# Loading order and layout of x, and per-matrix waits of TensorE, in an eight-core recurrent attention and expert kernel

## The diff under test

On the host, x is stored with the token's place in its tile first, so that each half of x is one run of 2 KB per partition in memory instead of four runs of 512 bytes. `vec` (mix vectors and biases, 23.5 KB) moves from SyncE's queue to ScalarE's, and the late modulation weights (256 KB) from ScalarE's queue to SyncE's, behind the second half of x. TensorE's one wait for four (then seven) mixed matrices before tile 0's projections becomes one wait for each matrix.

```diff
         @block.sync
         def _(sp):
-            x_by_tile = x_d.rearrange("(t p) d -> p t d", p=N)
-            sp.dma_start(x_tok[:, 0:PRE, :], x_by_tile[:, 0:PRE, :]).then_inc(ev("x_loaded"), 16)
-            sp.dma_start(vec[:, :], vec_d[:, :]).then_inc(ev("w_loaded"), 16)
+            sp.dma_start(x_tok[:, 0:PRE, :], x_d[:, 0:PRE, :]).then_inc(ev("x_loaded"), 16)
             sp.dma_start(w_in[:, 0:4, :], w_d[:, 0:4, :]).then_inc(ev("w_loaded"), 16)
             sp.dma_start(w_in[:, 4:8, :], w_d[:, 4:8, :]).then_inc(ev("w_rest_loaded"), 16)
-            sp.dma_start(x_tok[:, PRE:, :], x_by_tile[:, PRE:, :]).then_inc(ev("x_own_loaded"), 16)
+            sp.dma_start(x_tok[:, PRE:, :], x_d[:, PRE:, :]).then_inc(ev("x_own_loaded"), 16)
+            sp.dma_start(wmod[:, 256:768], wmod_d[:, 256:768]).then_inc(ev("mod_rest_loaded"), 16)
...
                     m = PROJ.index(what)
+                    if t == 0:
+                        pe.wait_ge(ev("w_shifted"), m + 1)
+                        pe.wait_ge(ev("w_mixed"), m + 1)
                     mm(ps_proj(t, m), w_prev[:, m, :], prev, stop=False)
...
                 if step == "pe_front":
                     pe.wait_ge(ev("h1_ready"), t + 1)
-                    if t == 0:
-                        pe.wait_ge(ev("w_mixed"), 4)
-                        pe.wait_ge(ev("w_shifted"), 4)
...
                 if step == "pe_late":
                     pe.wait_ge(ev("h1_ready"), t + 1)
-                    if t == 0:
-                        pe.wait_ge(ev("w_mixed"), 7)
-                        pe.wait_ge(ev("w_shifted"), 7)
...
         @block.scalar
         def _(act):
             act.dma_start(cond[:, :], cond_d[:, :]).then_inc(ev("cond_loaded"), 16)
+            act.dma_start(vec[:, :], vec_d[:, :]).then_inc(ev("w_loaded"), 16)
             act.dma_start(wmod[:, 0:256], wmod_d[:, 0:256]).then_inc(ev("mod_loaded"), 16)
-            act.dma_start(wmod[:, 256:768], wmod_d[:, 256:768]).then_inc(ev("mod_rest_loaded"), 16)
...
-        mine["x"] = np.concatenate([x[b, :HALF], x[b, half * HALF:(half + 1) * HALF]])
+        mine["x"] = np.concatenate([x[b, :HALF], x[b, half * HALF:(half + 1) * HALF]]).reshape(TILES, N, D).transpose(1, 0, 2)
```

## The computation

```python
mod = silu(c) @ wmod                      # six vectors of 128: sa, ca, ga, sb, cb, gb
h = layernorm(x) * (1 + ca) + sa          # x: 4 x 1024 x 128
prev = shift(h, 1)                        # token t-1, zero at t = 0
proj(mix, W) = (h + (prev - h) * mix) @ W.T          # for r, w, k, v, a, b, g
# 16 heads of 8: a recurrence over the 1024 tokens
S = S * exp(w_t) + (S a_t) b_t^T + v_t k_t^T;  o_t = S r_t
x = x + ga * ((groupnorm(o) * g) @ W_o.T + b_o)
h = layernorm(x) * (1 + cb) + sb
x = x + gb * (shared expert(h) + top-2 of 8 experts(h))
```

## Where the time went without the edit

| what | value |
|---|---|
| median of 3 runs | 206.11 us (204.6 to 206.35) |
| the profiled execution's own time | 204.88 us |
| its span on the slowest core (core 0) | 203.0 us |
| spans of the 8 cores | 199.0 to 203.0 us |
| PE, PEld, DVE, ACT, POOL busy | 93%, 85%, 73%, 54%, 54% |
| PE in the chain that ended last | 38% of the span |
| load of half of x, 256 KB, issue to landing (core 0) | 5.4 us |
| load of half of the projection weights, 256 KB | 7.1 us |
| load of the late modulation weights, 256 KB | 7.3 us |

### One profiled run, no edit

The page is one execution under the profiler, slowest core; times in us unless marked ns, Lnnn a source line. Parts: engine busy times, 40 slices in busy tenths (PEclk is TensorE's granted clock), DMA queues, the critical chain, the costliest instruction groups (busy, mean ns, idle before and its releaser), DMA issues. The chain is left out here.

```text
span 203.0 us, 4758 instructions; the slowest of 8 cores (199.0 to 203.0 us)
## 1 busy us (share of the span) xinstructions
PE 188.4 (93%) x1396; PEld 172.5 (85%) x1396; DVE 148.0 (73%) x616; ACT 109.5 (54%) x313; POOL 109.0 (54%) x213
## 2 busy tenths in 40 slices
PE   2888999999989999999699999999998998999993
PEld 2688787998789898788577898999998998899993
DVE  7536476357999998999798999799949985716123
ACT  4398838345034243110001456896599778987661
POOL 5014799999999999997899829309000000000000
PEclk9999999999999999999999999999999999999999
DMA  5779946675447067098046306350520000000001
GB/s 122 205 256 309 298 139 145 173 187 157 107 129 174 15 169 144 6 255 159 3 129 189 98 0 161 103 155 0 146 65 0 5 0 0 16 0 2 3 0 39
DMA packets 21817, 21.63 MB, mean 107 GB/s; under 512 B 2720, under 2 KB 21152, under 8 KB 21536
## 3 DMA queue, kind: packets, MB, share of 16 engines
q1 hardware_dynamic: 16176, 17.27, 32.0%
q10 hardware_dynamic: 5616, 4.07, 8.3%
HBM read 6.39 MB, written 0.26 MB: 33 GB/s over the span
## 5 line engine op out<-in xcount | busy, mean ns | idle before, releaser
L932 ACT ACTIVATE late<-bank,vec 128x128 f32<-128x128 f32 x144 | 40.6, 374 | 7.4 <-PE bank L623 7.3
L623 PE MATMUL bank<-w,late 128*128 128x128 f32 x288 | 37.2, 278 | 0.1
L623 PE MATMUL bank<-late,w 128*128 128x128 f32 x288 | 36.1, 276 | 0.6 <-DVE x_tok L1384 0.6
L623 PE MATMUL bank<-ones_hd,ident 128*128 128x256 f32 x120 | 32.2, 402 | 3.8 <-POOL center L958 3.8
L623 PEld LDWEIGHTS bank<-w,late 128*128 128x128 f32 x288 | 34.5, 192 | 1.3 <-ACT late L932 0.7
L623 PEld LDWEIGHTS bank<-late,w 128*128 128x128 f32 x288 | 34.0, 192 | 0.8 <-DVE x_tok L1384 0.8
L1273 DVE TENSOR_REDUCE bank<-terms 128x8 f32<-128x72 f32 x128 | 29.6, 231 | 2.7
L1266 DVE TENSOR_TENSOR terms<-bank,moves 128x64 f32<-128x64 f32 x128 | 27.9, 218 | 4.5 <-DMA moves<-send 2.2
L623 PEld LDWEIGHTS bank<-ones_hd,ident 128*128 128x128 f32 x120 | 23.0, 202 | 6.9 <-POOL center L958 3.8
L623 PE MATMUL bank<-mul,ones_hd 128*128 128x128 f32 (+2 forms) x72 | 23.9, 427 | 1.2 <-DVE terms_kq L1195 0.7
L562 POOL TENSOR_TENSOR m_terms<-send,ops 128x1024 f32<-128x1024 f32 x8 | 19.1, 2382 | 10.8 <-DMA ops<-send 9.8
(11 more groups left out here) (171 smaller groups left out, 321.6 us busy)
## 6 DMA issues: line engine op xcount, KB each, us to landing
ops<-send SPq DMA_DIRECT2D x48, 128.0 KB, 2.9
w<-in_w SPq DMA_DIRECT2D x2, 2304.0 KB, 13.9
moves<-send SPq DMA_DIRECT2D x28, 128.0 KB, 2.6
ops<-send ACTq DMA_DIRECT2D x16, 128.0 KB, 3.5
moves<-send SPq DMA_DIRECT2D x16, 64.0 KB, 2.2
moves<-send ACTq DMA_DIRECT2D x16, 64.0 KB, 2.5
x_tok<-in_x SPq DMA_DIRECT2D x2, 256.0 KB, 5.4
late<-in_w SPq DMA_DIRECT2D x2, 256.0 KB, 7.1
```

The costliest lines, as they stand in the source:

```text
L623: return pe.matmul(out, lhs_t, rhs, start=start, stop=stop)
L932: act.activation(hid[n_ % 2][:, m, :], ps_ffn[n_ % 3][:, m * N:(m + 1) * N], ACT.Silu, bias=vec[:, BE1 + part * HB + m:BE1 + part * HB + m ...
```

## Expected

The prediction took the kernel's start to be bound by the load of the projection weights, with TensorE busy for 93% of the span. It summed 206.11 - 1.6 - 0.3 = 204.2 us, with a range of 202.4 to 206.0 us.

## On the chip

Change in run time: +0.7%.

| | before | changed |
|---|---|---|
| median of the comparison, 19 runs each | 205.64 us | 206.47 us |
| ratio to before, 95% interval | | 1.007 (1.0043 to 1.0096) |
| the profiled execution's own time | 204.88 us | 206.0 us |
| its span on the slowest core | 203.0 us (core 0) | 204.1 us (core 2) |
| spans of the 8 cores | 199.0 to 203.0 us | 200.3 to 204.1 us |

The change made the kernel slower by 0.7% in this comparison.

A forecast was written before the change was run, and what follows sets the result against it.

The forecast's parts named there:

- the gain of 1.9 us: Whole forecast gain from 206.11 to 204.2 us: 1.6 us at core 0's start plus 0.3 us from cores starting early.
- the start is bound by the projection weights: Start of core 0: ScalarE idle for 2.69 us until the first projection weights landed; 256 KB and vec leave their way.
- core 0 could gain 1.6 us: Mixing on core 0 could start at 7.3 us, as on core 3, instead of 8.92, and not much sooner.
- a further 0.3 us: End of kernel: core 3 ends 4.0 us before core 0, others that start early end later; part of the surplus counted.
- the separate waits add little: TensorE before core 0's first projection: h, ending at 10.55 us, would hold it to the same moment as the mixed matrix.
- the late modulation weights, moved behind x, would not stall TensorE: After the start: these weights land later, but TensorE uses them only at 12.82 us, so no stall expected.
- The other side: Loads share bandwidth and land no sooner; modulation weights, now last, hold TensorE before tile 1 about a microsecond: 207.1 us.

## Looking back

### Why the prediction was wrong

The prediction was 204.2 us, with a range of 202.4 to 206.0 and 0.06 for slower by over 1%; the kernel took 206.47 us, 0.7% slower than before, outside the range. Of the 206.11 us that it started from, 0.47 us was the sample of three runs (19 runs gave 205.64); the gain of 1.9 us was the miss.

The main cause: the early modulation weights (128 KB, for the scale and shift of h) land about 3 us later (at a mean of 8.1 instead of 5.1 us), and TensorE, which multiplies with them before tile 0 can be scaled, waits. Its modulation matmul moved from 6.56 us on every core to a mean of 8.26 us, and after the wait it ran much of tile 0 at half pace (a matmul of 128 columns, a pair of records in the trace, every 0.43 instead of 0.22 us). With only that load issued ahead of vec (the mix vectors and biases, 23.5 KB) again, the kernel took 204.93 us, beside 205.61 for the kernel before; with vec alone moved in the kernel before, 206.29 us. Most of the loss came through the pace: with three filler matmuls in the gap, and the load landing no sooner, the changed kernel took 204.89 us. The median span of a core is 201.1 us before, 203.3 changed and 201.55 with these fillers, so they gave back 1.75 of the 2.2 us lost.

- That the start is bound by the projection weights, and that they would come earlier. The second half held: over the cores, the mixing of these weights on ScalarE began at 6.98 instead of 7.90 us, and on core 0 at 7.16 instead of 8.92. The late modulation weights (256 KB), though, had not stood ahead of them: both were issued at 1.85 us, in two queues.
- That core 0 could gain 1.6 us, "since the work ahead of the mixing then binds". This is the step that failed: the term of 1.6 us took every other input of tile 0 as early enough. I took the bound from a core of the kernel before, in which the modulation weights had long landed, and asked only what the moved loads had stood in front of, not what they were put in front of. vec went ahead of the early modulation weights in ScalarE's queue, and the projection weights left 0.6 us earlier beside them. The gain of 1.6 us on core 0 became 0.13 us of loss at the first projection (10.60 to 10.73 us), and a mean loss of 1.21 us over the cores.
- That a further 0.3 us would come from the cores that start early ending earlier still. There was no gain to pass on; that a shift of the start reaches the end held, but as a loss: 2.07 us at tile 0's end, 1.6 us in the mean span of the profiled cores.
- That the separate waits add little. Held: with one wait for four and one for seven matrices put back in the changed kernel the ratio to before was 1.007 (1.0003 to 1.010), against 1.004 (1.0004 to 1.006) for the whole change, both by the medians of all executions under 212 us.
- That the late modulation weights, moved behind x, would not stall TensorE. Held: TensorE waited for them on no core, in front of the product behind tile 0 that uses them. The same care was not given to the early ones.
- The other side as I told it, 207.1 us through the late modulation weights or loads that land no sooner, named the wrong load. Its time was near by luck.
- Not foreseen at all: the pace. After waiting between 6.8 and 9.3 us, TensorE ran tile 0's projections in a mean of 3.75 instead of 2.89 us. With three more fillers in the gap they took 2.70 us, although the modulation weights landed no sooner.

One number needs care: the median core lost about 2 us, the time only 0.8. The time is that of the slowest of eight cores. In the kernel before, 14 of 30 executions had a core with a mean clock under 0.995 as the slowest, at a median of 203.5 us for all such cores against 200.9 for the others. In the changed kernel 1 of 18 had, at 202.9 against 203.4 us: the others are what moved. That this hides part of the loss is argued from these counts, not tested.

### What to carry to other kernels

When a load is moved out of the way of one consumer, list for both queues every load that is now issued behind or beside it, with the consumer and the time at which that consumer needs it: here a load of 128 KB had 1.5 us of slack and landed 3 us later. A bound taken from a core where everything came early says what could be gained only if the other loads stay where they are. And where TensorE must wait for a load near the start, give it filler matmuls that last until the load lands: with three of them the changed kernel took 0.9925 of its time (0.990 to 0.9945) and stood no higher than the kernel before. They aren't free: where nothing had to be waited for, in the kernel before, the same three put the modulation matmul 2.3 us later, and the median core 0.35 us in two executions, which is within the noise.

### What the hardware showed that I had not expected

TensorE began at half pace in every kernel here (where nothing was added to them, its first three fillers of 256 columns, six records, took 2.92 to 2.93 us), and how long it stayed there, or fell back, went with idle stretches in the first 10 us. Over the eight profiles, tile 0's projections took over 3 us on 27 of the 29 cores that had waited for the early modulation weights (by 0.15 to 3.15 us), and on 4 of the 35 that had not. The wait alone doesn't decide it: after waits of 0.81 and 1.03 us two cores ran tile 0 in 2.7 us, and with the x layout alone, core 1 shows no wait from its first filler to the end of tile 0's projections, yet kept half pace up to 13.1 us and took 4.50 us. What sets the moment on each core isn't shown. This is that core's timeline:

```profile
8.69 1.06 PE L622 MATMUL bank<-ones_hd,ident 128*128 128x256 f32 x2
9.54 0.77 PE L622 MATMUL bank<-h,w_prev 128*128 128x128 f32 x2
...
10.53 0.63 PE L622 MATMUL bank<-h,w_prev 128*128 128x128 f32 x2
```

The pace can also fall again. In the kernel before, on core 2, TensorE ran at full pace, waited 1.90 us for a mixed matrix, and then took 0.43 us per pair until 13.9 us. Core 2's timeline of the kernel before:

```profile
7.88 0.60 PE L623 MATMUL bank<-ones_hd,ident 128*128 128x256 f32 x2
10.39 0.78 PE L623 MATMUL bank<-h,w_prev 128*128 128x128 f32 x2 [1.90 <-DVE w_cur L1130]
...
12.23 0.63 PE L623 MATMUL bank<-h,w_prev 128*128 128x128 f32 x2
...
13.90 0.39 PE L623 MATMUL bank<-h,w_prev 128*128 128x128 f32 x2
```

The windows of the changed kernel on core 4 (window, its length, busy us of each engine, then PEclk, DMA share, GB/s) show such a fall as a granted clock: 1.00 from 8 to 10 us, after a wait of 1.96 us, with a pair of 128-column records in 0.38 us; then 0.50 from 12 to 14 us, the 1.2 GHz level, and nearly 2.4 GHz again from 14 us. The first row is of matmuls at the full pace, the next ones are the windows.

```profile
9.67 0.38 PE L622 MATMUL bank<-ident,gn_c 128*128 128x128 f32 x2
```

```profile
8.00:10.00 2.00, 1.29 (x9) 1.27 (x10) 0.64 (x5) 0.66 (x3) 0.00 (x0) 1.00 0.64 202
10.00:12.00 2.00, 1.82 (x9) 1.42 (x8) 2.00 (x12) 1.83 (x5) 0.00 (x0) 0.70 0.46 140
12.00:14.00 2.00, 2.00 (x11) 2.00 (x11) 0.51 (x3) 0.79 (x1) 0.00 (x0) 0.50 0.85 267
14.00:16.00 2.00, 2.00 (x20) 2.00 (x19) 0.00 (x0) 1.51 (x7) 0.09 (x1) 0.94 1.14 341
```

But the granted clock doesn't show every such stretch. On core 2 of the changed kernel it reads 1.00 in a window in which pairs started every 0.43 us and TensorE did 11 matmuls, as many as core 4 did at 0.50:

```profile
12.00:14.00 2.00, 2.00 (x11) 2.00 (x11) 0.42 (x3) 1.40 (x2) 0.00 (x0) 1.00 0.84 286
```

Near the start the durations, not that column, say at which pace TensorE ran. Nor do the mean clocks of the spans: 26 of 144 lay under 0.995 in the changed kernel and 31 of 240 before, while tile 0 was slow on eight cores and on one of the two profiles. The Trainium skill ("TensorE: Matmul & The Clock Gate", Part 1) says that the slow level is the default and that activity releases it, and warns that the trace's clock events have been seen to be unreliable. The first fillers at half pace in every kernel here agree with the first, and the 1.00 beside 0.43 us with the second.
